# The FFN of a cross-attention block in seven block products instead of eight

## The edit

Gate and up, and the output projection, are each a product of 2 x 2 blocks. The new kernel forms each in seven block products with sums of operand blocks and of results (Strassen's scheme in its variant with shared sums). One mixing stage goes over all 14 token tiles; the residual and half of the transposed x go to DRAM. Then `gate_up` runs 56 steps, one for 256 rows of w1 or w3 and 896 tokens: seven products of 512 inner rows, each four chunks of three matmuls with 448 columns, into four PSUM banks a step (`OUT`), two sets of banks alternating. ScalarE scales the raw weights, VectorE transposes them in 32 x 32 blocks (`make_wT`; the loads put the blocks where they belong), and VectorE forms the sums of weight blocks (`sums`). The first 28 steps store the transposed weights, the second 28 (the other token half) read them back. GpSimd forms the sums of blocks of h and of w2, and all seven operands of the output projection go to DRAM. `down` then does seven products of 1792 inner rows over seven token tiles each, with 512 columns, and VectorE adds the results into y, which starts as the residual.

The diff, cut to the new stages (indentation shortened):

```diff
+def load_raw(sp, mi):
+    p, m = mi // 2, mi % 2
+    rows = (w1, w3)[m][2 * P * p:2 * P * (p + 1), :].rearrange(
+        "(c i) (q n) -> q i c n", i=BL, q=Q4)
+    for q in range(Q4):
+        sp.dma_start(raw[q * BL:(q + 1) * BL, :, :], rows[q]).then_inc(raw_loaded, 16)
...
+def gate_up(xT):
...
+    NM = 2 * NP
+    A_, B_, C_, D_ = ([bank[j], bank[j + 4]] for j in range(4))
+    OUT = [A_, B_, D_, C_, A_, B_, C_]
+    FIRST = [True, True, True, True, False, True, False]
...
+    def w_source(mi, i):
+        return (quarter(mi, 0, 0), S[:, 1, :, :], S[:, 2, :, :], S[:, 0, :, :],
+                quarter(mi, 0, 1), quarter(mi, 1, 1), S[:, 3, :, :])[i]
...
+            def store_wT(mi):
+                sp.wait_ge(wT_made, 4 * mi + 4)
+                sp.dma_start(wt_scr[mi], wT[:, mi % 2]).then_inc(wT_stored[mi % 2], 16)
...
+            for mi in range(2 * NM):
...
+                    store_h(mi // 2 - 1)
+                if mi >= NM + 2 and mi % 2 == 0:
+                    store_w2((mi - NM) // 2 - 1)
+                if mi >= NM - 1 and mi % 2 == 1 and mi + 1 < 2 * NM:
+                    load_raw2((mi + 1 - NM) // 2)
+                if NM <= mi + 2 < 2 * NM:
+                    load_wT(mi + 2)
+                if mi + 2 < NM:
+                    store_wT(mi + 2)
+                    if mi + 3 < NM:
+                        load_raw(sp, mi + 3)
+            store_w2(NP - 1)
+            store_h(2 * NP - 1)
...
+            def scale_raw(mi):
+                p, m = mi // 2, mi % 2
+                act.wait_ge(raw_loaded, 64 * (mi + 1))
+                for a in range(2):
+                    for s in range(2):
+                        part = raw[:, 4 * a:4 * a + 4, s * P:(s + 1) * P]
+                        nc.scalar.activation(part, part, ACT.Copy,
+                                             scale=sc13[:, m, 2 * p + a, s:s + 1]
+                                             ).then_inc(raw_scaled, 1)
...
+            def split_w(mi, i):
+                if i in (0, 4, 5):
+                    wait_wT(act, mi)
+                else:
+                    act.wait_ge(S_made, 4 * mi + {1: 3, 2: 2, 3: 1, 6: 4}[i])
+                wait(act, prod, 7 * (mi - 1) + i + 1)
+                nc.scalar.activation(WH[:, i, :, :], w_source(mi, i), ACT.Copy
+                                     ).then_inc(w_hi, 1)
...
+                    if nxt:
+                        split_w(mi + 1, i)
+                    if i == 2 and mi + 2 < NM:
+                        scale_raw(mi + 2)
...
+            def make_wT(mi, n):
+                r, s = n // 2, n % 2
+                if n == 0:
...
+                src = raw[:, :, :].rearrange("p (q r) (s b j) -> p r s b q j",
+                                             r=2, s=2, j=BL)[:, r, s]
+                dst = quarter(mi, r, s).rearrange("p b (q j) -> p b q j", j=BL)
+                nc.vector.transpose(dst, src).then_inc(wT_made, 1)
...
+            def sums(mi):
+                a11, a12, a21, a22 = [quarter(mi, a, b) for a in range(2) for b in range(2)]
+                s1, s2, s3, s4 = (S[:, k, :, :] for k in range(4))
...
+                nc.vector.tensor_tensor(s1, a21, a22, ALU.add).then_inc(S_made, 1)
+                nc.vector.tensor_tensor(s3, a11, a21, ALU.subtract).then_inc(S_made, 1)
+                dve.wait_ge(S_made, 4 * mi + 1)
+                nc.vector.tensor_tensor(s2, s1, a11, ALU.subtract).then_inc(S_made, 1)
+                dve.wait_ge(S_made, 4 * mi + 3)
+                nc.vector.tensor_tensor(s4, a12, s2, ALU.subtract).then_inc(S_made, 1)
+            def split_w(mi, i):
+                dve.wait_ge(w_hi, 7 * mi + i + 1)
+                to_lo(WL[:, i, :, :], w_source(mi, i), WH[:, i, :, :]).then_inc(w_lo, 1)
...
+            for mi in range(2 * NM):
+                P_, up, nxt = mi // 2, mi % 2 == 1, mi + 1 < 2 * NM
+                for i in range(7):
+                    dve.wait_ge(prod, 7 * mi + i + 1)
+                    if i == 0 and nxt:
+                        sums(mi + 1)
+                    if i == 1:
...
+                        dve.wait_ge(first_out, mi + 1)
+                        add(mi, 1, B_, 0)
+                    elif i == 2:
+                        dve.wait_ge(summed, 5 * mi + 1)
+                        add(mi, 2, D_, 1)
+                    elif i == 3:
+                        dve.wait_ge(summed, 5 * mi + 2)
+                        add(mi, 0, C_, 2)
+                    elif i == 4 and up:
+                        hidden(P_, H11, A_[1][:, 0:TB], 1)
+                    elif i == 5:
+                        dve.wait_ge(summed, 5 * mi + 3)
+                        add(mi, 2, B_, 2)
+                    elif i == 6:
+                        add(mi, 1, C_, 1)
+                    if mi == NM - 1:
+                        split_x(1, i)
+                    if nxt:
+                        split_w(mi + 1, i)
+                    if up and i >= 4:
+                        dve.wait_ge(summed, 5 * mi + i - 1)
+                        b, slot = ((H22, 0), (H21, 2), (H12, 1))[i - 4]
+                        hidden(P_, b, su[:, slot, :], i - 2)
+                    if i >= 3 and mi + 2 < NM:
+                        make_wT(mi + 2, i - 3)
+                    if i < 4 and mi >= NM and up:
+                        make_w2T((mi - NM) // 2, i)
         @block.tensor
         def _(pe):
...
+            for mi in range(2 * NM):
+                g, P_, m = mi // NM, mi // 2, mi % 2
+                for i in range(7):
+                    pe.wait_ge(w_lo, 7 * mi + i + 1)
+                    if mi % NM == 0:
...
+                        pe.wait_ge(first_out, mi + 1)
+                    elif i == 5:
+                        pe.wait_ge(summed, 5 * mi + 1)
+                    elif i == 6:
+                        pe.wait_ge(summed, 5 * mi + 3)
+                    for k in range(KH):
                         last = split_product(
...
+def down():
...
+            of = out.rearrange("b q n -> (b q) n")
+            sp.wait_ge(b_stored, 112 * NP)
+            load_b(0, 0)
+            for stored in h_stored:
+                sp.wait_ge(stored, 48 * NP)
+            load_a(0)
+            sp.wait_ge(sh_stored, 64 * 2 * NP)
+            load_b(0, 1)
+            load_a(1)
+            for stored in res_stored:
+                sp.wait_ge(stored, 16 * NT_TOK // 2)
+            n_res = 0
+            for t in range(MT):
+                for r in range(2):
+                    for at, n, tok in rows(r, t):
+                        sp.dma_start(y[at:at + n, r, t, :], y_scr[tok:tok + n, :]
+                                     ).then_inc(y_loaded, 16)
+                        n_res += 1
+            for n in range(N):
+                i, t = n // MT, n % MT
+                if n + 2 < N:
+                    load_a(n + 2)
+                if t in (0, MT - 1) and i + 1 < 7:
+                    load_b(i + 1, 0 if t == 0 else 1)
+                if n and (n - 1) // MT in FINAL:
+                    store((n - 1) // MT, (n - 1) % MT)
+            store(6, MT - 1)
...
+            def out_tile(n):
+                i, t = n // MT, n % MT
+                acc, v = bank[n % 8][:, :], V[:, t, :]
+                dve.wait_ge(done, n + 1)
+                if n == 0:
+                    dve.wait_ge(y_loaded, 16 * sum(len(rows(r, t)) for r in range(2)
+                                                   for t in range(MT)))
...
+            for n in range(N):
+                i, t = n // MT, n % MT
+                pe.wait_ge(a_lo, n + 1)
...
+                for p in range(NP):
+                    if t == 0:
+                        pe.wait_ge(b_lo, NP * i + p + 1)
+                    s = ring(i, p)
+                    last = split_product(
+                        pe, bank[n % 8][:, :], (AH[:, n % 2, p, :], AL[:, n % 2, p, :]),
+                        (BH[:, s, :], BL_[:, s, :]), p == 0, p == NP - 1)
...
+    mixing(xT)
+    gate_up(xT)
+down()
```

Before, the last part was:

```diff
-for half in range(2):
-    mixing(half, y, x2_h, x2_l)
-    ffn(half, y, x2_h, x2_l)
```

More of the change, by code:

```diff
@@ L50, in build_program @@
     TB = HALF // 2
-    TT = HALF // P
+    NT_TOK = TOK // P
+    NP = NI // 2
+    KH = KT // 2
+    Q4 = 4
+    BL = P // Q4
+    DQ = D // Q4
+    MT = HALF // P
     FB = 512
@@ L69, in sem, with split_product @@
         return top.enter_context(nc.semaphore(name))
-    def split_product(pe, acc, lhs, rhs, first, last):
+    def split_product(pe, acc, lhs, rhs, first, last, onto=False):
         (lh, ll), (rh, rl) = lhs, rhs
-        pe.matmul(acc, lh, rh, start=first, stop=False)
-        pe.matmul(acc, lh, rl, start=False, stop=False)
-        return pe.matmul(acc, ll, rh, start=False, stop=last)
+        pe.matmul(acc, lh, rh, start=first, stop=False, skip_group_check=onto)
+        pe.matmul(acc, lh, rl, start=False, stop=False, skip_group_check=onto)
+        return pe.matmul(acc, ll, rh, start=False, stop=last, skip_group_check=onto)
     def to_lo(dst, src, hi):
```

(253 more changed lines are left out.)

691 lines of the change are left out of this document (382 added, 309 removed).

## The computation

```python
x = x + xattn(layernorm(x), ctx, Wq, Wk, Wv, Wo)     # 32 heads of 32, 8 key/value heads
n = layernorm(x)                                     # [1792, 1024]
g, u = n @ dequant(w1).T, n @ dequant(w3).T          # w1, w3: [3584, 1024]
h = silu(g) * u                                      # [1792, 3584]
x = x + h @ dequant(w2).T                            # w2: [1024, 3584]
```

## Where the time went without the edit

| | |
|---|---|
| time, median of 3 runs | 2780.91 us (2779.09 to 2782.96) |
| the profiled execution: its own time / its span | 2780.45 / 2778.7 us |
| TensorE matmul busy | 2703.4 us, 97% |
| TensorE weight loads busy (overlap the matmuls) | 2318.6 us, 83% |
| VectorE busy | 1271.1 us, 46% |
| ScalarE busy | 789.0 us, 28% |
| GpSimd busy | 476.7 us, 17% |
| mean DMA traffic | 100 GB/s |
| granted TensorE clock, mean | 0.983 |

### Its profile

One profiled execution on the slowest core, in us unless ns is written; L12 is line 12 of the kernel. 1 busy time (PEld: TensorE's weight loads), 2 busy tenths in 40 slices (PEclk: granted clock), 3 DMA queues, 4 the chain that ended last, 5 costly groups with the idle time before them and its releaser, 6 DMA issues. The chain is left out here.

```text
span 2778.7 us, 39477 instructions
## 1 busy us (share of the span) xinstructions
PE 2703.4 (97%) x14320; PEld 2318.6 (83%) x14320; DVE 1271.1 (46%) x2198; ACT 789.0 (28%) x1452; POOL 476.7 (17%) x221
## 2 busy tenths in 40 slices
PE   7989999999987999999999999999999999999999
PEld 7978778878754788888888888878888888888888
DVE  6426777777764433333333333335433334433343
ACT  3222445444443232222222222221211211112110
POOL 1000454454552231111111111100000000000000
PEclk9999999999988999999999999999999999999999
DMA  7536555545453242222222223333211111211101
GB/s 215 166 87 162 131 142 137 145 134 137 112 123 121 98 145 106 91 91 98 98 91 91 98 103 115 95 103 113 70 67 45 60 45 46 69 51 60 45 30 53
DMA packets 184786, 277.32 MB, mean 100 GB/s; under 512 B 62368, under 2 KB 140576, under 8 KB 184720
## 3 DMA queue, kind: packets, MB, share of 16 engines
q1 hardware_dynamic: 184720, 276.43, 32.3%
HBM read 190.20 MB, written 85.72 MB: 99 GB/s over the span
## 5 line engine op out<-in xcount | busy, mean ns | idle before, releaser
L74 PE MATMUL bank<-x_h,f_w_h 128*128 128x448 f32 x1792 | 667.3, 372 | 3.1 <-DVE f_w_l L80 3.1
L76 PE MATMUL bank<-x_h,f_w_l 128*128 128x448 f32 x1792 | 657.6, 367 | 0.0
L75 PE MATMUL bank<-x_l,f_w_h 128*128 128x448 f32 x1792 | 657.4, 367 | 0.0
L74 PEld LDWEIGHTS bank<-x_h,f_w_h 128*128 128x128 f32 x1792 | 337.5, 188 | 31.6 <-DVE f_w_l L80 3.5
L76 PEld LDWEIGHTS bank<-x_h,f_w_l 128*128 128x128 f32 x1792 | 337.3, 188 | 29.7
L75 PEld LDWEIGHTS bank<-x_l,f_w_h 128*128 128x128 f32 x1792 | 337.8, 189 | 28.4
L1342 DVE TENSOR_TENSOR f_hf<-bank,f_gate 128x448 f32<-128x448 f32 x112 | 69.7, 622 | 603.0 <-PE bank L76 524.7
L1354 DVE TENSOR_TENSOR y<-bank,y 128x512 f32<-128x512 f32 x392 | 270.3, 690 | 151.1 <-PE bank L76 148.4
L691 DVE TENSOR_REDUCE a_nm<-bank 112x1 f32<-112x375 f32 x512 | 265.0, 531 | 116.8 <-PE bank L826 113.3
L74 PE MATMUL bank<-f_w_h,f_h_h 128*128 128x512 f32 x784 | 312.5, 399 | 0.0
L76 PE MATMUL bank<-f_w_h,f_h_l 128*128 128x512 f32 x784 | 306.4, 391 | 0.0
(11 more groups left out here) (105 smaller groups left out, 3919.0 us busy)
## 6 DMA issues: line engine op xcount, KB each, us to landing
stash<-in_L_ffn_w SPq DMA_DIRECT2D x84, 512.0 KB, 4.5
weight_scratch<-f_wt SPq DMA_DIRECT2D x84, 512.0 KB, 2.7
stash<-weight_scratch SPq DMA_DIRECT2D x84, 512.0 KB, 4.0
stash<-in_ctx SPq DMA_DIRECT2D x48, 500.0 KB
a_qst<-q_scratch SPq DMA_DIRECT2D x96, 224.0 KB, 4.8
a_kst<-k_scratch SPq DMA_DIRECT2D x96, 188.0 KB, 4.3
stash<-in_L_xattn_Wo SPq DMA_DIRECT2D x64, 128.0 KB, 4.0
q_xn<-in_x SPq DMA_DIRECT2D x16, 448.0 KB, 5.9
```

What stands on the lines that cost most here:

```text
L74: pe.matmul(acc, lh, rh, start=first, stop=False)
L75: pe.matmul(acc, lh, rl, start=False, stop=False)
L76: return pe.matmul(acc, ll, rh, start=False, stop=last)
```

## Timing with the edit

Faster: a run takes 4.2% less time than it did.

The kernel after takes 2662.27 us (median of 4 runs, 2658.46 to 2666.38), against 2780.0 us before: a ratio of 0.9575, 95% interval 0.9554 to 0.9596, so 118 us less. The profiled execution took 2665.88 us, with a span of 2663.8 us.

What follows compares the result with a forecast made beforehand. TensorE was taken to set the time in both FFN halves. Savings of 302 us less 115 for the loop and 85 for three starts left about 100 us off: 2,680 us, range 2,590 to 2,755 us.

Steps and rivals of the forecast that it cites:

- one mixing start less: Mixing stage: it runs once instead of twice, saving one start, about 15 us.
- fewer products: FFN on TensorE: seven products for eight, 134 us less for those of 448 columns, 69 us less for 512.
- transposes off TensorE: First FFN half: weight transposes leave TensorE, 84 us less.
- the raw buffer's loop: First 28 gate-up steps: one raw-weight buffer makes a step about 21 us against 16.8, some 115 us added.
- three starts: Splitting x (30 us), again for the second token half (18), output stage loading residual before its first sum (37): about 85 us added.
- The longer first half of the kernel before: FFN before: first half 1,001 us, second 917; about 84 us more, mostly for transposing weights on TensorE.
- The 16.8: Gate and up: TensorE's time for a step, 84 products at 0.200 us, 16.8 us.
- The strongest way to slower: First 28 steps: loop at 27 us a step through slow small-packet loads or strided transposes, 285 us lost, about 2,850 us; slower: 0.06.

## Review

### Why the prediction was right

The kernel became 118 us faster for two reasons, both on TensorE: seven block products for eight, and weight transposes moved to VectorE. With one mixing start less that saved about 310 us; about 195 of it were given back: 90 in the first 28 steps of gate and up, where a single buffer for raw weights set the pace and TensorE waited, and about 105 in the starts of stages. With the eighth product put back on TensorE alone the kernel took 2789.25 us instead of 2662.27 and the gain was gone; with a second raw buffer alone it took 2577.41 us.

The forecast was a fall of 100 us, to 2,680 us. Its terms, and what the runs put in their place:

| term | forecast, us | measured, us | from |
|---|---|---|---|
| fewer products | -203 | -203 | 672 x 0.2026 and 294 x 0.2267 us, the spacing after |
| transposes off TensorE | -84 | -80 | 4/3 of 59.7, three quarters left out |
| one mixing start less | -15 | -27 | 99.7 + 93.0 + 5.3 before, 187.8 after less its last wait of 17.1 |
| the raw buffer's loop | +115 | +90 | first 28 steps, 602.5 against 512.5 with two buffers |
| three starts | +85 | +105 | 38, 28 and 39, below |
| sum | -102 | -115 | medians: -118; the two profiled executions, from which the stages are read: -115 |

The mechanism was forecast rightly in the main. That the sum came so close is in part luck: the loop was put 25 us too high, the three starts 20 us too low, and the two errors nearly cancel. The loop, the transposes and the saved products were varied by runs; the mixing start and the three starts are read from the traces alone.

- Products at TensorE's own pace were the right price where TensorE paces. Put back, the eighth product cost 56 us in the second 28 steps and 69 us in the output stage, and nothing (602.5 to 601.3 us) in the first 28. The 56 us were expected to be 69; all products of that stage then came every 0.2027 us instead of 0.2067. Thus -203 is what TensorE no longer does; a part of it only appears once the loop is gone.
- The longer first half of the kernel before was laid to the transposes on TensorE, and not to the bank copies or the scaling beside them. Leaving out three quarters of them in the kernel before took 59.7 us off (one run; 62 forecast).
- The loop (transposes, a 1 MB store, a 1 MB load, four scalings, VectorE's work around the next four transposes) was forecast at 21 us a step and measured at 20.6. Its parts: 10.4 us for store and load (10 forecast), 2.6 us of scaling, and by turns 8.7 and 6.5 us of VectorE (8 forecast). It cost 90 us rather than 115 because a turn stood against 17.0 us and not 16.8, 3.6 us a step for 4.2, and because it set 24 of the 28 steps: the first two and the two at the switch of token halves take the same with either buffer, within 3 us. The 16.8 came from reading 75 products in 15.00 us as 0.200 us each; that window also takes in a product that began before it and six of 512 columns, and the products of 448 columns in it began every 0.2027 us.
- The three starts, splitting x, splitting it again for the second token half, and loading the residual for the output stage, were 20 us under-sized in sum. The first step of gate and up begins after 17.1 us of idle TensorE and takes 38.3 us for 17.0, about 38 us in all (30 forecast). The two steps around the switch of token halves cost 14 and 13 us more than a plain one, measured with two buffers (18 forecast). The output stage begins after 21.1 us, and its first three tiles take 46.3 us for 28.6, so 39 us (37 forecast). Here the size came out and the reason only in part: the 21.1 us pass with the loads and splits of the first operands, and the residual's loads are issued 1.4 us before the first product. The third tile comes late: its operand, issued behind them, lands 19.1 us after its issue (9.6 for the first tile's), TensorE stands still for 12.8 us before it, and VectorE waits 15.9 us for the residual.
- The strongest way to slower, a loop of 27 us a step through slow loads or strided transposes, did not come: store and load took the 10.4 us, and a 32 x 32 transpose of 128 x 512 took 0.70 us, as much as the sum it was likened to (0.69).
- What the profile names and what set the time differ. In the 24 steps that the loop set, TensorE's waits all end on VectorE's sums of results. With GpSimd's sums of h cut to 16 of 448 columns VectorE's sums of weight blocks fell from 1.15 to 0.70 us in the median, and the kernel stayed at 2661.36 us. One step further back stands ScalarE, waiting 123.2 us in ten pairs for the loads, and that wait is what the second buffer removed.

### What to carry to other kernels

When work leaves the engine that paces a kernel, look for the buffer whose reuse closes a loop through DMA and the engines that took the work over, and add up one turn of it: here 10.4 + 2.6 + 8.7 us (6.5 in every second turn) stood against 17 us of TensorE, and a second buffer in idle space was worth 85 us. The engine named at the end of a wait need not be the cause: go back along the waits to the one that never has slack. And price each saving in the stage where it falls, for the same product was worth its full time in two stages and nothing in the third.

### What the runs showed of the hardware that was not expected

VectorE and GpSimd slow each other when both work from SBUF. The timeline of the kernel after, three of GpSimd's four sums of h and, between them in time, VectorE's sums of weight blocks (columns: start us, us, engine, line, operation):

```profile
1283.65 1.15 POOL L1264 TENSOR_TENSOR g_Sh<-stash 128x448 f32<-128x448 f32 x1 [35.44 <-DVE stash L1479]
...
1284.28 1.06 DVE L1445 TENSOR_TENSOR stash<-stash 128x512 f32<-128x512 f32 x1
...
1284.87 1.48 POOL L1267 TENSOR_TENSOR g_Sh<-g_Sh,stash 128x448 f32<-128x448 f32 x1
1285.26 1.63 DVE L1446 TENSOR_TENSOR stash<-stash 128x512 f32<-128x512 f32 x1
...
1286.31 1.59 POOL L1269 TENSOR_TENSOR g_Sh<-stash 128x448 f32<-128x448 f32 x1
1286.82 1.63 DVE L1448 TENSOR_TENSOR stash<-stash 128x512 f32<-128x512 f32 x1
```

VectorE's sum of two SBUF operands takes 1.63 us for 0.69, and GpSimd's 1.59 us for 1.13 at its fastest; the ends alternate. With GpSimd's sums cut to 16 of 448 columns, VectorE's were back at 0.70 us in the median. VectorE's sums with one operand in PSUM stayed between 0.580 and 0.626 us in all 280 cases; 17 of them lay beside a sum of GpSimd's and took 0.608 to 0.625 us. The Trainium skill states this in "SBUF — State Buffer", section "SBUF: two separate sides": a VectorE instruction with two SBUF inputs and a GpSimd instruction that reads SBUF exclude each other for a whole instruction. The trace agrees that such pairs delay each other; that they exclude each other for a whole instruction it does not show, for each engine's ends come 1.55 us apart, less than the 0.69 + 1.13 us of the two by themselves.

After each gap of 3.5 to 6.0 us in TensorE, matmuls come every 0.37 us for a while instead of 0.20 (the 1.2 GHz level), and the granted clock from 1130 to 1550 us is 0.93; about 2 us a pair go that way. With the gaps cut to 2 us at most by the eighth product, or but for two closed by the second raw buffer, it is 0.99 over the same stretch. TensorE also has two steady paces 2% apart, both at a granted clock of 1.00: steps of 17.02 and of 17.36 us for the same 84 matmuls (0.2026 and 0.2067 us each), and 0.2027 us through the second 28 steps of the kernel with the eighth product put back. No run shows what chooses between them.
